# Attention scores of two heads in one array over two PSUM banks, with one maximum instruction per unit

## The diff under test

The two score banks of a unit become one array of 1,024 columns over two banks, of which the two heads are slices; the matmuls and exponentials go to the same columns as before. The maxima of both heads are taken by one `tensor_reduce` with four groups of 256 columns, which waits for the scores of both heads and counts `bias_ready` once for a unit. The exponentials of both heads wait for that count.

```diff
-        SC = [[ctx.enter_context(nc.psum_tensor(f"SC{i}{h}", [P, 512], F32)) for h in range(2)] for i in range(2)]
+        SCORES = [ctx.enter_context(nc.psum_tensor(f"SC{i}", [P, 1024], F32)) for i in range(2)]
+        SC = [[t[:, h * 512:(h + 1) * 512] for h in range(2)] for t in SCORES]
...
             def exps(b, u, h):
                 g = at(b, u)
-                act.wait_ge(bias_ready, 2 * g + h + 1)
+                act.wait_ge(bias_ready, g + 1)
...
             def maxima(b, u):
-                for h in range(2):
-                    dve.wait_ge(scores_ps, 2 * at(b, u) + h + 1)
-                    nc.vector.tensor_reduce(
-                        nbias[u % 4][:, 2 * h:2 * h + 2], SC[u % 2][h][:].rearrange("p (c k) -> p c k", c=2),
-                        AX.X, ALU.max, negate=True).then_inc(bias_ready, 1)
+                dve.wait_ge(scores_ps, 2 * at(b, u) + 2)
+                nc.vector.tensor_reduce(nbias[u % 4][:], SCORES[u % 2][:].rearrange("p (r k) -> p r k", r=4),
+                                        AX.X, ALU.max, negate=True).then_inc(bias_ready, 1)
```

## The program it belongs to

```python
def _L0_attn_ref(x, w_q, w_k, w_v, w_o):
    ...
    q = jnp.einsum('bsd,hdk->bhsk', x, w_q)
    k = jnp.einsum('bsd,hdk->bhsk', x, w_k)
    v = jnp.einsum('bsd,hdk->bhsk', x, w_v)
    scores = jnp.einsum('bhqk,bhmk->bhqm', q, k) * scale
    weights = jax.nn.softmax(scores, axis=-1)
    z = jnp.einsum('bhqm,bhmk->bhqk', weights, v)
    ...
    z = jnp.einsum('bse,ed->bsd', z, w_o)
    return x + z
```

## Where the time went without the edit

| | before |
|---|---|
| median of 3 runs | 743.27 us (742.87 to 743.67) |
| the profiled execution | 741.65 us, its span 739.8 us |
| PE busy | 680.3 us (92%) |
| ACT busy | 525.5 us (71%) |
| DVE busy | 525.4 us (71%) |
| POOL busy | 372.7 us (50%) |
| maxima, L925 | 256 instructions, 160.2 us, 683 ns each |
| exponentials, L742 | 512 instructions, 234.6 us, 481 ns each |

### Profiler output for the unedited kernel

How to read it: one execution, slowest core, us unless ns; L and a number is a source line. 1 busy time by engine, 2 the same in 40 slices (tenths; PEclk the granted TensorE clock), 3 DMA queues, 4 the chain that set the end, 5 groups by cost and what they waited for, 6 DMA issues and landing times.

```text
span 739.8 us, 15978 instructions
## 1 busy us (share of the span) xinstructions
PE 680.3 (92%) x5468; PEld 533.1 (72%) x5468; DVE 525.4 (71%) x1417; ACT 525.5 (71%) x1599; POOL 372.7 (50%) x253
## 2 busy tenths in 40 slices
PE   5981988899999999999999999999999999997793
PEld 3840965677777777877777778777777777774493
DVE  6870525867888778788877887887888786874351
ACT  3660325898788888888988888888888888882231
POOL 4676342445444474546446544646474455543253
PEclk9566999999999999999999999999999999999998
DMA  9972250000000100010001000100000000000230
GB/s 257 326 235 66 68 160 29 16 15 2 1 1 1 30 30 2 1 31 30 1 2 52 1 1 2 38 1 2 16 10 1 2 18 5 1 2 18 75 86 26
DMA packets 37663, 30.78 MB, mean 42 GB/s; under 512 B 4138, under 2 KB 34557, under 8 KB 37584
## 3 DMA queue, kind: packets, MB, share of 16 engines
q1 hardware_dynamic: 32192, 23.14, 10.7%
q0 software_dynamic: 4096, 5.94, 2.4%
q10 hardware_dynamic: 1296, 0.69, 0.3%
HBM read 15.40 MB, written 18.97 MB: 46 GB/s over the span
## 4 chain that ended last, share of the span: by engine, by line
PE 78%; POOL 5%; issue 5%; DVE 4%; DMA 4%; ACT 3%; POOLq 0%; DVEq 0%; SPq 0%; ACTq 0%
PE Z L1161 16%; PE PT L1139 15%; PE SC L1125 13%; PE SC L1108 5%; PE SC L1109 4%; PE SC L1110 4%; POOL disp L354 3%; PE PJ L1172 2%; PE PJ L1174 2%; PE PJ L1173 2%; PE SC L1147 2%; PE SC L1149 2%; PE SC L1148 2%; ACT shared L742 2%; PE PJ L415 1%
## 5 line engine op out<-in xcount | busy, mean ns | idle before, releaser
L634 POOL TENSOR_TENSOR shared<-shared,rsum 128x1024 f32<-128x1024 f32 x128 | 239.8, 1893 | 211.2 <-DVE rsum L934 211.2
L742 ACT ACTIVATE shared<-SC,nbias 128x256 f32<-128x256 f32 x512 | 234.6, 481 | 66.4 <-DVE nbias L925 66.4
L925 DVE TENSOR_REDUCE nbias<-SC 128x2 f32<-128x512 f32 x256 | 160.2, 683 | 9.2 <-PE SC L1125 8.4
L1139 PEld LDWEIGHTS PT<-ident,shared 128*128 128x128 f32 x1024 | 118.3, 141 | 21.8 <-issue 6.4
L1139 PE MATMUL PT<-ident,shared 128*128 128x128 f32 x1024 | 133.0, 273 | 0.8 <-ACT X L752 0.8
L742 ACT ACTIVATION_READ_ACCUMULATOR shared<-SC,nbias 128x1 f32 x512 | 109.1, 213 | 0.0
L752 ACT ACTIVATE X<-PT 128x512 f32<-128x512 f32 x128 | 81.7, 639 | 15.7 <-PE PT L1139 15.7
L941 DVE COPY X<-PT 128x512 f32<-128x512 f32 x128 | 87.3, 682 | 7.2 <-PE PT L1139 7.2
L1125 PE MATMUL SC<-kTh,qTh 64*128 64x256 f32 x512 | 79.2, 305 | 0.3 <-DVE yTl L907 0.2
L934 DVE RECIPROCAL rsum<-sums 128x4 f32<-128x4 f32 x128 | 22.6, 177 | 71.9 <-ACT shared L742 71.6
L1125 PE MATMUL SC<-kTh,qTl 64*128 64x256 f32 x512 | 72.4, 279 | 0.0
(11 more groups left out here) (195 smaller groups left out, 1392.5 us busy)
## 6 DMA issues: line engine op xcount, KB each, us to landing
disp<-empty SPq DMA_DIRECT2D x8, 516.0 KB, 6.4
wqk<-disp SPq DMA_DIRECT2D x12, 258.0 KB, 2.8
X<-in_x_dram SPq DMA_DIRECT2D x4, 512.0 KB, 7.0
ewo<-in_wo_dram SPq DMA_DIRECT2D x8, 256.0 KB, 7.6
x_dram<-shared SPq DMA_DIRECT2D x4, 512.0 KB
X<-in_wi_dram SPq DMA_DIRECT2D x8, 256.0 KB, 5.8
shared<-x_dram SPq DMA_DIRECT2D x8, 256.0 KB, 3.0
out_dram<-r_row SPq DMA_DIRECT2D x8, 256.0 KB, 2.5
```

What stands on the lines that cost most here:

```text
L634: nc.gpsimd.tensor_tensor(v, v, bc(rsum[q][:], SEQ), ALU.mult).then_inc(prob_ready, 1)
L742: ins = nc.scalar.activation(prob[u % 4][:, h, c, :], SC[u % 2][h][:, c * SEQ:(c + 1) * SEQ], ACT.Exp, bias=nbias[u % 4][:, k:k + 1], accu ...
L925: nc.vector.tensor_reduce(nbias[u % 4][:, 2 * h:2 * h + 2], SC[u % 2][h][:].rearrange("p (c k) -> p c k", c=2), AX.X, ALU.max, negate=True ...
L1139: ins = nc.tensor.transpose(PT[h][:, j * SEQ + c * P:j * SEQ + (c + 1) * P], prob[u % 4][:, h, c, j * P:(j + 1) * P], ident[:])
```

## Expected

TensorE was taken to bound the attention, busy 535.10 of 540 us, with no work removed; a delay round the ring of 0.36 us a step adds 23 us to 742, giving 766 us, range 752 to 777.

## Timing with the edit

Change in run time: +3.2%.

The kernel with the change takes 765.3 us (764.02 to 769.93, 4 runs) against 743.07 us (741.5 to 743.67, 4 runs) for the one before. The ratio is 1.0319, with a 95% interval of 1.0285 to 1.0353: it became slower by 22.2 us. The profiled execution took 765.68 us, with a span of 763.8 us.

A forecast was written before the change was run, and what follows sets the result against it.

The forecast's parts named there:

- The maximum over 1,024 columns: On VectorE, one instruction for both heads' maxima was estimated at 0.68 + 0.53 = 1.21 us, against 1.28 for a pair.
- VectorE's saving: Joining the maxima saves 0.07 us per unit, 9 us of VectorE over 128 units, in an engine not the bound.
- The delay of 0.53 us: On ScalarE, the first head's exponentials need the long maximum, so they begin about 0.53 us later.
- a ring: Exponentials, ScalarE's rounding of q, VectorE's low part of k, next scores: the whole delay comes round with it.
- the low part of k on VectorE: The last edge claimed for the ring: the next scores need it; 8.10 us from one to the next.
- a slack of 0.38 us: In the stretch read, 8.10 + 0.53 = 8.63 us exceeds the 8.48 mean step by 0.15, over 64 steps 10 us.
- those with more VectorE work: Steps with more VectorE work in the ring have no such slack and pay all 0.53 us, over 64 steps 34 us.
- The mean: The cost taken per step of the attention, between 0.15 and 0.53 us: 0.36 us, 23 us in all.
- The way to no change: VectorE's saving and the slack before the scores absorb the delay, TensorE stays the bound, 742 us; within 0.2% had chance 0.08.

## Review

### Why the prediction was right, and where it was not

The cause of the slowdown: the first head's exponentials on ScalarE had begun after the first of two maxima on VectorE, and now wait for the maximum over both heads. They begin 1.26 us after the start of the maxima instead of 0.73. In the kernel before, with that wait alone put in (two maxima of 512 columns, separate banks), the time was 768.89 us, 3.5% more (interval 3.2 to 3.8%); with the array over two banks alone it was 742.27 us against 741.67. The change itself cost 22.2 us. In what follows a step is one pair of heads for two sequences, a unit is one of the two sequences, and q and k of the next step are split into a rounded high part (ScalarE) and a low part (VectorE).

- **The maximum over 1,024 columns was estimated at 1.21 us.** It took 1.216. The 0.53 us in that estimate, for the second 512 columns, does not follow from the two times that it names, 0.68 us for one maximum and 0.60 for each further one in a row, which only put it below 0.60; measured, the further columns took 0.535. VectorE's saving was real (525.4 us busy before, 513.6 after) and worth next to nothing, since before the change VectorE was busy for 80% of the attention and TensorE for 99%: what counts of VectorE is when its results come, not how much it does.
  The Trainium skill's Perfetto Trace Analysis, in Optimizing Scalar/DVE Operations, says of engines that are not saturated and cause bubbles on others that "breaking up instructions may allow work to be completed sooner". The trace agrees from the other side: joining two made the bubble, 0.53 us in front of the first exponential.
- **The delay of 0.53 us comes round a ring** from the exponentials over q and k to the next scores and their maxima. Right: TensorE's share of the chain that ended last fell from 78% to 35%, with VectorE and ScalarE at 21% each.
- **The ring was said to close through the low part of k on VectorE.** This step failed. In a step without extra work it closes through ScalarE's copy of the even half of the transposed probabilities, for which TensorE's second block of transposes in a step waits, since it writes to the same banks; the scores stand behind the transposes. When VectorE was made to take the low part of k ahead of its own copy of the odd half, the time rose from 765.3 to 785.26 us, as the transposes then waited for that copy. The low part of k is only the next edge: with the copy moved ahead of the rounding of k on ScalarE, a step without extra work shrank from 8.67 to 8.54 us, and there the low part of k gates: the scores begin 0.10 us after it. The sum wasn't hurt, as both edges follow the same exponentials.
- **Steps without extra work were given a slack of 0.38 us, those with more VectorE work none.** The mean was near, 0.34 us a step measured where 0.36 was taken, but this way of sharing it out was wrong, and that the mean came out is luck. The slack was read against the mean step of 8.48 us, and that mean holds steps in which TensorE has more work. A step without extra work took 8.24 us before and 8.67 after: it pays 0.43 of the 0.53, so its slack was 0.1. The slack lies in the steps with more work for TensorE (four more transposes, router matmuls or rank matmuls), 8.68 to 9.12 us long before: four of the five pay 0.1 us each. The two steps with a statistics instruction on VectorE pay 0.50 and 0.87. The errors of the different kinds of step cancelled.
- **VectorE's own queue was no term of the sum.** The second of these statistics steps, and the one just ahead of it (the fifth step with more work for TensorE, which pays 0.51), have their first maxima 1.41 and 1.47 us after the start of the scores instead of 1.01, since VectorE still had extra work of the step before to do. Before the change the scores came later after the low part of k, 0.79 us instead of 0.3, and that work fitted in.
- **That a long maximum costs only where ScalarE is idle** was not in the prediction. With the long maximum in the first unit of each step alone the kernel took 767.27 us, with it in the second alone 751.38 us; the latter's cost lies in the two steps of eight where VectorE's statistics stand before the second maxima, 0.59 us each. The kernel before took 741.67 us in the same series.
- **The way to no change** was that slack and VectorE's saving would absorb the half microsecond. The slack did, nearly, in four steps of eight. The saving came in on the ring in the steps with statistics alone, some 0.06 us each (from the first exponential to the rounding of q 3.91 us before, 3.85 after). In the others only the first maximum of the first pair lay on the ring, and that one became longer.

Not settled is why the steps without extra work of the kernel with the long maximum in the first unit alone were 0.06 us longer than those with the change.

### What to carry to other kernels

Here, joining two small instructions saved 0.07 us a pair on an engine that did not bound the time, and delayed the first consumer by the length of the second half, 0.53 us. Before joining, ask what the consumer does meanwhile, and join only where it is still busy with earlier work. Read a ring's slack step by step, against steps of the same kind: a mean over steps with and without extra work for the bounding engine puts the slack in the wrong steps. To find which edge closes a ring, follow the chain of waits through one step with no extra work, then move one instruction that stands on the edge.

### What the runs showed of the hardware

A VectorE maximum over 1,024 columns that lie in two PSUM banks took 1,216 ns, 535 more than one over 512 columns in one bank (681), which is 1.04 ns for each further column, while TensorE went on to write the other unit's banks. No cost of crossing the bank is seen in that: the second half took less than the 600 ns at which maxima over one bank follow each other. No run takes such a cost by itself. Two short maxima back to back took 1.29 us and one long one 1.22, so joining saved 0.07 us.

The Trainium skill's Perfetto Trace Analysis, in Optimizing Scalar/DVE Operations, gives about 125 ns of overhead for each VectorE instruction on PSUM. For these maxima the measured saving per instruction taken away was 70 ns, and the measurement decides.
